# Two opening blocks made one, and statistics, totals and degrees regrouped around the edge counts

## What was changed

The two opening blocks become one, `opening`. The rows there get the scale of both normalisations in one step (r01, from two square roots); ScalarE turns the result twice, plain for the features' product (and undoes the second scale when it takes the product) and with gain and shift for the heads. The head rows, their squares and the plain rows are made on VectorE and ScalarE behind the bins. The bin sums on TensorE follow the second product, not the fourth; 40 scatters stand in this block and 120 in the attention, where it was 30, 30 and 100. Edge loads are issued ahead of the weights.

In the count block ScalarE clears the counts in two halves and writes the loops on the diagonal, instead of GpSimd and VectorE; the statistics come in two halves of five tiles; the counts are spread three groups to each of six output tiles, with none behind, and VectorE sums the counts under the last four output tiles. TensorE's degree matmuls, the root and the reciprocal end this block. In `gcn` the scaling of the rows comes first.

```diff
-SCATTERED = (30, 60, EC)
+        self.bins.count(dve)
+SCATTERED = (40, EC)
...
-                pool.memset(k.CT[:].rearrange("p t n -> p (t n)").bitcast(F32), 0.0).then_inc(zeroed, 1)
...
+                pe.wait_ge(totalled, NT)
+                pe.wait_ge(kept, 3 * EGROUPS)
+                for d in range(NT):
+                    mm = pe.matmul(k.PS[0:PT, 4, d:d + 1], wide[:, d * PT:(d + 1) * PT], k.ones[0:PT, 0:1],
+                                   start=True, stop=True)
+                mm.then_inc(degreed, 1)
...
+                def clear(i):
+                    tiles = slice(half * i, half * (i + 1))
+                    act.activation(k.CT[:, tiles, :], iota[:].rearrange("p (o n) -> p o n", o=1).to_broadcast([PT, half, N]),
+                                   ACT.Copy, scale=0.0).then_inc(zeroed, 1)
...
+                act.wait_ge(iotas, 1)
+                clear(0)
                 keep(0)
                 keep(1)
+                deviate(0)
+                clear(1)
+                act.wait_ge(zeroed, 2)
+                for t in range(NT):
+                    act.activation(k.CT[:, t, t * PT:(t + 1) * PT], k.ident[0:PT, 0:PT], ACT.Copy).then_inc(looped, 1)
+                deviate(1)
...
+                act.wait_ge(degreed, 1)
+                act.activation(root[:], k.PS[0:PT, 4, 0:NT], ACT.Sqrt).then_inc(rooted, 1)
...
+                def measure(i):
+                    for t in range(half * i, half * (i + 1)):
...
+                measure(0)
+                one_hots(2)
+                invert(0)
                 for t in range(3):
                     normalise(t)
-                dve.wait_ge(zeroed, 1)
-                for t in range(5):
+                measure(1)
+                dve.wait_ge(looped, NT)
+                add(0)
+                one_hots(3)
+                add(1)
+                normalise(3)
+                one_hots(4)
+                add(2)
+                normalise(4)
+                invert(1)
+                normalise(5)
+                for t in range(3, 5):
                     one_hots(2 + t)
                     add(t)
                     normalise(3 + t)
...
+                def total_up(*tiles):
+                    for i in tiles:
+                        if i > 1:
+                            dve.wait_ge(totalled, i - 1)
+                        dve.tensor_tensor(total, k.CT[:, 0, :] if i == 1 else total, k.CT[:, i, :], ALU.add).then_inc(totalled, 1)
...
+                take(NT - 5)
+                dve.wait_ge(added, EGROUPS)
+                total_up(1, 2, 3)
+                take(NT - 4)
+                total_up(4, 5, 6)
+                take(NT - 3)
+                total_up(7, 8, 9)
+                dve.wait_ge(totalled, NT - 1)
+                dve.tensor_copy(wide, total).then_inc(totalled, 1)
+                take(NT - 2)
                 take(NT - 1)
...
-DOWN_COUNTS = tuple(range(25 + 2 * t, 27 + 2 * t) for t in range(7)) + tuple(range(39 + t, 40 + t) for t in range(3))
+DOWN_COUNTS = tuple(range(25 + 3 * t, min(28 + 3 * t, EGROUPS)) for t in range(6)) + ((),) * 4
...
+SQUARES = {5: (0, 1), 6: (2, 3), 7: (4, 5), 8: (6, 7), 9: (8, 9)}
...
+def opening(nc, k, a):
...
+                edges.load(sp)
+                sp.dma_start(W[:], chunks_of(a["L0_gnn_W"])).then_inc(weights, 16)
...
+                edges.clear(sp)
+                for i in range(NT // 2):
+                    sp.wait_ge(taken, 2 * i + 2)
+                    send(sp, rows_of(k.features)[:, 2 * i:2 * i + 2, :], HS[:, 2 * (i % 2):2 * (i % 2) + 2, :], kept[i % 2])
...
+                pool.memset(k.HV[:, :, :, DH0:DH0 + 1], 1.0).then_inc(ones, 1)
+                pool.wait_ge(edges.cleared, BOTH)
+                pool.wait_ge(edges.bins.positioned, 1)
+                scatter_edges(pool, k, 0)
...
+                def features(t):
+                    if t == 0:
+                        pe.wait_ge(weights, 16)
+                    pe.wait_ge(stored, t + 1)
+                    if t >= 2:
+                        pe.wait_ge(taken, t - 1)
+                    for h in range(2):
+                        for c in range(KD):
+                            mm = pe.matmul(pair(t)[:, h, :], F[:, t % 2, c, :], W[:, c, h * HALF:(h + 1) * HALF],
+                                           start=(c == 0), stop=(c == KD - 1))
+                    mm.then_inc(made, 1)
+                for t in range(NT):
+                    pe.wait_ge(normal, t + 1)
+                    if t >= 1:
+                        pe.wait_ge(stored, t)
+                    for c in range(KD):
+                        mm = pe.transpose(k.PS[:, c // 3, (c % 3) * PT:(c % 3 + 1) * PT],
+                                          k.XN[:, t, c * 128:(c + 1) * 128], k.ident[0:PT, 0:PT])
+                    mm.then_inc(turned, 1)
+                    if t >= 1:
+                        features(t - 1)
+                    if t == 2:
+                        edges.bins.tensor(pe)
...
+                features(NT - 1)
...
+                def take(t):
+                    act.wait_ge(made, t + 1)
+                    if t >= 4 and t % 2 == 0:
+                        act.wait_ge(kept[t // 2 % 2], BOTH * (t // 4))
+                    act.activation(halves(HS[:, t % 4, :]), pair(t), ACT.Copy, scale=std1[:, t:t + 1]).then_inc(taken, 1)
+                act.wait_ge(aggregated, NT)
+                act.activation(col(std0[:]), mv[:, :, 1:2], ACT.Sqrt, bias=k.ln_eps[0:PT, :]).then_inc(root0, 1)
+                act.wait_ge(small, 3)
+                act.activation(std1[:], r01[:], ACT.Sqrt, bias=k.ln_eps[0:PT, :]).then_inc(root1, 1)
+                act.wait_ge(folds, 32)
+                act.wait_ge(root1, 1)
+                for t in range(NT):
+                    act.wait_ge(turned, t + 1)
+                    if t >= 2:
+                        act.wait_ge(made, t - 1)
+                    act.activation(F[:, t % 2].rearrange("p (a b) n -> p a b n", a=2),
+                                   k.PS[:, 0:2, 0:3 * PT].rearrange("p a (b n) -> p a b n", b=3), ACT.Copy)
+                    for c in range(KD):
+                        ins = act.activation(k.FT[:, c, t * PT:(t + 1) * PT],
+                                             k.PS[:, c // 3, (c % 3) * PT:(c % 3 + 1) * PT],
+                                             ACT.Identity, bias=gc[:, 1, c:c + 1], scale=gc[:, 0, c:c + 1])
+                    ins.then_inc(stored, 1)
+                    if t >= 1:
+                        take(t - 1)
+                    for i in SQUARES.get(t, ()):
+                        act.wait_ge(rows, i + 1)
+                        if i >= 2:
+                            act.wait_ge(summed, i - 1)
+                        act.activation(by_head(squares[:, i % 2, :]), k.HV[:, i, :, 0:DH0], ACT.Square).then_inc(squared, 1)
+                take(NT - 1)
...
+                def heads(t):
+                    dve.tensor_tensor(k.HV[:, t, :, 0:DH0], by_head(k.XN[:, t, :]), by_head(gb[:, 0, :]), ALU.mult)\
+                        .then_inc(gained, 1)
+                    dve.wait_ge(gained, t + 1)
+                    dve.tensor_tensor(k.HV[:, t, :, 0:DH0], k.HV[:, t, :, 0:DH0], by_head(gb[:, 1, :]), ALU.add)\
+                        .then_inc(rows, 1)
+                def plain_rows(t):
+                    dve.wait_ge(turned, t + 1)
+                    dve.wait_ge(gained, t + 1)
+                    dve.tensor_scalar(k.XN[:, t, :], k.X[:, t, :], mv[:, t, 0:1], r0[:, t:t + 1],
+                                      ALU.subtract, ALU.mult).then_inc(plain, 1)
+                def sums(t):
+                    dve.wait_ge(squared, t + 1)
+                    dve.tensor_reduce(k.DG[:, t, :], by_head(squares[:, t % 2, :]), AX.X, ALU.add).then_inc(summed, 1)
...
+                for t in range(NT):
+                    dve.tensor_scalar(k.XN[:, t, :], k.X[:, t, :], mv[:, t, 0:1], r01[:, t:t + 1],
+                                      ALU.subtract, ALU.mult).then_inc(normal, 1)
+                edges.vector(dve)
+                dve.wait_ge(normal, NT)
+                dve.wait_ge(affine, 2 * BOTH)
+                heads(0)
+                edges.bins.put(dve)
+                edges.bins.owners(dve)
+                dve.memset(k.proj[:], 0.0).then_inc(copied, 1)
+                for t in range(1, 7):
+                    heads(t)
+                for t in range(7, NT):
+                    heads(t)
+                    sums(t - 7)
...
+                for t in range(NT - 7, NT):
+                    sums(t)
+                    plain_rows(t - (NT - 7))
+                for t in range(7, NT):
+                    plain_rows(t)
...
-                act.wait_ge(looped, NT)
                 open_block(0)
-                open_block(1)
-                act.wait_ge(degreed, 1)
-                act.activation(root[:], k.PS[0:PT, 7, 0:NT], ACT.Sqrt).then_inc(rooted, 1)
-                act.wait_ge(inverted, 1)
                 act.wait_ge(k.features_back, BOTH)
```

(164 more changed lines are left out.)

71 lines of the change are left out of this document (14 added, 57 removed).

## The program it belongs to

```python
xn = _layernorm(x, axis=-1)
x = x + _L0_gnn_ref(xn, edge_index, L0_gnn_W, L0_gnn_b) + _L0_mix_ref(xn[None], ...)[0]
...
def _L0_gnn_ref(x, edge_index, W, b):
    loops = jnp.arange(n); row, col = [src, loops], [dst, loops]
    deg = segment_sum(ones, col); dinv = where(deg > 0, rsqrt(deg), 0.0)
    h = x @ W
    return segment_sum(h[row] * (dinv[row] * dinv[col])[:, None], col) + b
def _L0_mix_ref(x, ...):                     # 12 heads of 64
    h = _layernorm(x, ln1_g, ln1_b)
    q_p, k_p = softmax features of h per head; attn = q_p (k_p^T h) / (q_p . sum k_p)
    x = x + attn
    return x + gelu(_layernorm(x, ln2_g, ln2_b) @ W1 + b1) @ W2 + b2
```

## Baseline

| | |
|---|---|
| time, median of 3 runs | 2032.86 us (2030.47 to 2035.85) |
| the profiled execution: time, span | 2027.97 us, 2026.2 us |
| busy: PE, DVE, ACT, POOL | 1682.8, 981.3, 623.2, 388.4 us |
| from one scatter to the next while VectorE is idle (74 to 116 us) | 1.49 us |
| PE busy in 0 to 118, 118 to 160, 160 to 400, 400 to 437, 437 to 580 us | 87.57, 11.93, 213.98, 18.80, 133.99 us |
| DVE busy in the same stretches | 39.22, 35.29, 124.29, 35.88, 136.10 us |
| one tile's six turns and its product on PE, from tile to tile | 8.4 us |
| the degree matmuls (L797) | 4.36 us |

### One profiled run, no edit

One profiled execution on the slowest core, in us unless ns is written; L12 is line 12 of the kernel. 1 busy time (PEld: TensorE's weight loads), 2 busy tenths in 40 slices (PEclk: granted clock), 3 DMA queues, 4 the chain that ended last, 5 costly groups with the idle time before them and its releaser, 6 DMA issues. The chain is left out here.

```text
span 2026.2 us, 19290 instructions
## 1 busy us (share of the span) xinstructions
PE 1682.8 (83%) x6454; PEld 1025.6 (51%) x6455; DVE 981.3 (48%) x1959; ACT 623.2 (31%) x1142; POOL 388.4 (19%) x322
## 2 busy tenths in 40 slices
PE   5936999779896999499993599999897884789598
PEld 3624666446564555266662366555552232556365
DVE  5264555499995122311114421113687996556232
ACT  1116555355332111011110242001325773432111
POOL 0477774100000000144431000200000000000254
PEclk9967999989997999699997799999897996689699
DMA  5110001010201222744445600000300000034564
GB/s 143 46 34 2 2 2 3 23 41 1 71 6 63 93 93 76 236 119 128 126 123 128 205 1 0 0 1 0 109 0 1 1 1 11 3 123 152 165 175 128
DMA packets 87814, 133.42 MB, mean 66 GB/s; under 512 B 47504, under 2 KB 59768, under 8 KB 87484
## 3 DMA queue, kind: packets, MB, share of 16 engines
q1 hardware_dynamic: 52822, 84.73, 14.2%
q0 software_dynamic: 34912, 47.66, 9.1%
HBM read 101.80 MB, written 34.03 MB: 67 GB/s over the span
## 5 line engine op out<-in xcount | busy, mean ns | idle before, releaser
L477 POOL DMA_INDIRECT edge_list<-KEY,EPOS x160 | 198.2, 1239 | 126.4 <-issue 122.0
L1625 POOL DMA_INDIRECT moe_ring<-normal_rows,LT x40 | 48.5, 1213 | 670.7 <-DVE LT L1568 624.3
L1687 PE MATMUL PS<-moe_W,moe_ring 128*125 x480 | 165.6, 496 | 3.0 <-ACT moe_ring L1749 3.0
L1709 PE MATMUL PS<-moe_W,moe_ring 128*125 x480 | 161.7, 487 | 2.1 <-ACT moe_ring L1759 2.1
L2389 PE MATMUL PS<-lin_W,FT_layer 128*125 128x384 f32 x480 | 157.0, 490 | 5.0 <-PEq L2270 2.5
L541 PE MATMUL PS<-dst_hot,src_hot 125*125 125x500 bf16 (+1 forms) x630 | 122.4, 352 | 24.7 <-DVE dst_hot L644 24.7
L808 PE MATMUL PS<-XN_layer,gcn_block 125*125 125x384 f32 x400 | 135.7, 496 | 1.3 <-DVE XN_layer L871 1.3
L2389 PEld LDWEIGHTS PS<-lin_W,FT_layer 128*125 128x125 f32 x480 | 90.7, 189 | 71.3 <-issue 4.9
L1687 PEld LDWEIGHTS PS<-moe_W,moe_ring 128*125 128x125 f32 x480 | 88.7, 192 | 60.2 <-issue 7.6
L1807 DVE TENSOR_TENSOR moe_ring<-PS,moe_ring 125x768 f32<-125x768 f32 x40 | 38.3, 958 | 162.7 <-PE PS L1709 162.7
L541 PEld LDWEIGHTS PS<-dst_hot,src_hot 125*125 125x125 bf16 x630 | 83.3, 141 | 65.5 <-DVE dst_hot L644 27.4
(11 more groups left out here) (350 smaller groups left out, 2789.6 us busy)
## 6 DMA issues: line engine op xcount, KB each, us to landing
moe_W<-in_L_ffn_w_fc SPq DMA_DIRECT2D x8, 1152.0 KB, 7.8
moe_W<-in_L_ffn_w_proj SPq DMA_DIRECT2D x8, 1152.0 KB, 14.4
moe_W<-in_L_ffn_W SPq DMA_DIRECT2D x8, 1152.0 KB, 11.3
lin_W<-in_L_mix_w_qkv SPq DMA_DIRECT2D x3, 2304.0 KB, 22.6
normal_rows<-moe_rt_Z SPq DMA_DIRECT2D x20, 336.0 KB
moe_sum_YG<-y_rows SPq DMA_DIRECT2D x10, 672.0 KB
X<-in_x SPq DMA_DIRECT2D x5, 672.0 KB
gcn_features<-HS_made SPq DMA_DIRECT2D x5, 672.0 KB
```

Of the source, the lines that this page charges most:

```text
L477: pool.indirect_dma_start(out=k.edge_list, out_offset=bass.IndirectOffsetOnAxis(ap=k.EPOS[:, c:c + 1], axis=0), in_=k.KEY[:, c:c + 1], in_ ...
L1625: pool.indirect_dma_start(out=XG[:, g % 2, :], out_offset=None, in_=k.rows_dram, in_offset=bass.IndirectOffsetOnAxis(ap=LT[:, g:g + 1], ax ...
L1687: mm = pe.matmul(k.PS[0:PT, 2 + j % 2, 0:F0], XT[:, c, :], W1[:, bass.ds(e, 1), c, :].rearrange("p o n -> p (o n)"), start=(c == 0), stop= ...
L1709: mm = pe.matmul(k.PS[0:PT, 5 + h, 0:HALF], GT[:, c, :], W2[:, bass.ds(e, 1), c, h * HALF:(h + 1) * HALF].rearrange("p o n -> p (o n)"), s ...
```

## A guess before measuring

Three stretches bound differently: TensorE's feature products set the opening's pace, scatters its new end, VectorE limits the count block, and serial work follows the output tiles. 46 + 5 - 2 + 12 = 61 us off 2032.86 gives 1972 us, range 1953 to 1992.

## Timing with the edit

| | before | changed |
|---|---|---|
| time, median (4 runs each) | 2033.36 us (2030.47 to 2035.85) | 1971.26 us (1970.29 to 1976.34) |
| the profiled execution: time, span | 2027.97, 2026.2 us | 1976.34, 1974.5 us |

The ratio is 0.97 with a 95% interval of 0.9679 to 0.9721: 62.1 us faster by the medians, where 61 were forecast. The profiled execution of the changed kernel was its slowest: behind the first aggregation matmul, where the change moves only a few small instructions, it took 1383.3 us, against 1374.5 us in the profile of before and 1373.9 to 1380.9 in those of the experiments.

A forecast was written before the change was run, and what follows sets the result against it.

The forecast's parts named there:

- The opening: Start to attention: second layernorm block dissolves into the first; attention block at 127 instead of 173.63, 46 us saved.
- the forecast 124: End of the merged opening: 40 scatters, starting at 58 us, end at 124 us.
- about 15 us sooner: Opening: scatters start about 15 us earlier than 72.46, say at 58, because bin sums come two tiles sooner.
- 1.65: Opening: mixed time per scatter in us, between 1.98 beside busy VectorE and 1.49 alone.
- VectorE beside GpSimd: Count block: VectorE's second split, 5.45 us beside GpSimd's 5.42 us clear, should be short without it; 5 us saved.
- The output tiles: Count block: three count groups per output tile make VectorE the limit there; 2 us lost.
- The tail: Last output tile to first aggregation matmul: 21 us of loops, totals and degrees before; 12 us saved.
- The totals: Tail: the totals go under the last output tiles.
- The degree matmuls: Tail: 4.36 us that stay serial, then a block boundary, router load and its transposes, about 4 us.
- The attention: Attention block: the 120 scatters left should still end inside it.

## Review

### Why the prediction was right

The forecast was 1972 us, 61 saved; the kernel took 1971.26, 62.1 saved. The main cause is the removal of the second opening block: the attention starts at 128.18 us instead of 173.63, 45.45 of the 60.5 us that the stages show. With the new opening alone, on the count block and aggregation of before, the kernel took 1986.27 us, 47 below its runs of before; with all but the opening, 2014.57, 19 below, of which the stages show 14.5.

**The opening (forecast 46, measured 45.45).** The mechanism was right: the forecast said that the scatters on GpSimd, not the products, would end the merged block; the last scatter ended at 125.82 us, the take of the last product at 118.32. With 30 of them there instead of 40 the attention started 4.8 us earlier (123.39), and with the write of the last features no longer waited for as well, 2.4 us behind the take of the last product. Three sizes in the step were off and in part cancelled: the last scatter ended 1.8 us behind the forecast 124. The scatters began at 60.96 us, not 58. The forecast had the bin sums, and the scatters with them, about 15 us sooner; they came 11.5 sooner (the sums at 49.69 instead of 61.17), because the first product began at 31.80 and not at 25.95. Of these 5.85 us, 1.7 lie ahead of the first tile's turns, most of it the second square root; 0.8 are ScalarE's wait for the gain and the shift before its first copy; 3.3 are the seven copies that ScalarE makes of the first tile from one pair of PSUM banks, with the second tile's turns behind them, all ahead of the product. With the product put ahead of those turns and the plain copy alone waited for, it began at 28.50, but a stall further on then made the scatters later, not earlier. They ran at 1.57 us each, (122.19 - 60.96) / 39, not 1.65. And the 40th came 2.43 us behind the 39th where others come 0.30 behind.

**VectorE beside GpSimd (forecast 5, measured 4.8).** VectorE's second split took 5.45 us beside GpSimd's 5.42 us clear and 0.25 beside ScalarE's clear of 5.41. With only the clear put back on GpSimd, the split was 5.45 again and the stretch up to the output tiles 4.6 us longer. The Trainium skill's page "SBUF — State Buffer", section "Who interferes with whom", says that when VectorE runs in one of its two-port modes, it or GpSimd, whoever issues first, gets the pair of ports that the two share for the whole instruction, and the other is fully blocked. The traces agree as far as the blocking goes, the split starting 0.09 us behind the clear and ending 0.12 us behind it; no run here shows the mode or the ports. One such pair is left in both kernels: VectorE's first split takes 1.29 us beside GpSimd's index row (IOTA) of 1.18.

**The output tiles (forecast 2 lost, measured 5.0).** This is the step that failed in size, the term of the sum for three count groups to a tile; that VectorE would be the limit there was right. What TensorE waited for in the output stretch, before and after (us in total, times, the longest):

```profile
PE PS L541 <- DVE dst_hot L644: 4.7, 1, 4.7
```

```profile
PE PS L544 <- DVE dst_hot L672: 7.9, 6, 4.7
```

Each tile with three groups makes TensorE wait 0.64 us for VectorE's one-hot rows, five times in all: 3.2 of the 5.0 us. The rest is TensorE's own busy time, 87.28 us instead of 85.38; the granted clock of the stretch was 0.96 instead of 0.98 (0.50, or 1.2 GHz, from 492.7 to 499.6 us, where before it was 0.50 from 544.8 to 548.2; both begin within the one wait of 4.7 us). The clock is worth about half of that: with only the clear put back on GpSimd the same code of the stretch ran at 0.98 and took 93.7 us, 0.9 less than 94.6. The last 1 us stays open. VectorE has the room elsewhere: behind the last count it is busy for 12.39 us of TensorE's 19.30. With the 17 groups over seven tiles instead of six the waits fell by 1.3 us, and the stretch took 92.5 us at 0.98, 1.2 less than those 93.7. So all that the clear gave is spent here, and the count block to its last output tile is as long as before (232.0 against 231.8 us).

**The tail (forecast 12, measured 15.3).** The totals do fit under the last tiles. The degree matmuls were entered at 4.36 us, as they run before, behind the last tile's add. They took 2.24 us and began 0.20 us before that add. Before, TensorE had been idle for 10.75 us ahead of them and they ran at a granted clock of 0.50; now they follow the output tiles without a break, at 1.00. The windows of before and of the changed kernel around them (behind the busy times of the five engines: granted clock, 0.50 for 1.2 GHz and 1.00 for 2.4, then DMA share and GB/s):

```profile
646.00:650.50 4.50, 4.36 (x20) 4.27 (x20) 0.03 (x1) 0.02 (x1) 0.00 (x0) 0.50 0.38 72
```

```profile
585.00:587.40 2.40, 2.34 (x21) 2.15 (x19) 0.96 (x1) 0.02 (x1) 0.00 (x0) 1.00 0.00 0
```

The two errors, 3 us too good for the tiles and 3.3 too poor for the tail, cancel: the total was nearer than its terms.

**The attention.** It takes 225.1 to 226.1 us in the profiles with 100, with 120 and with 130 scatters beside it, and no cost of their number is seen there, as assumed.

### What to carry to other kernels

A block with little work for its busiest engine is worth merging into a neighbour that has idle engines; its price is whatever ends the merged block, so list every chain that must land there (here the scatters, then the last write) and move each out in turn: 10 scatters fewer brought the attention 4.8 us sooner, and with the write waited for one block later as well the kernel took 1964.09 us. Work moved under a stage that two engines share is free only where the one that runs it has the room at that moment; packing the other work closer to make that room unbalanced the stage, and TensorE waited 3.2 us more for VectorE. A small chain taken over from a stretch in which TensorE stood idle should be priced at both of its clock levels.

### What the runs showed that was not expected

- In every trace a scatter is late after 39 in a row without a block's end between them: 2.3 to 3.1 us instead of 0.30 (before: the 100th and the 139th; with 40 in the opening: the 40th, then the 80th, 119th and 158th; with 30: the 70th, 109th and 148th). With 39 in the opening no scatter was late there and the attention started 2.4 us earlier; but GpSimd then came to the block's end 3.2 us behind its last scatter, where it was 2.6 with 30 and 1.5 with 40. The cause was not tried.
- A scatter takes 1.56 us beside VectorE's additions and multiplications of two tiles, against 1.19 alone.
- The write of the last feature rows landed 3.5 us after its issue with 40 and with 39 scatters, the last of them running beside it, and 3.4 us after with 30, where none did: the scatters did not delay it.
- TensorE's granted clock in the output stretch was not the same from profile to profile, 0.96 or 0.98 with the same code in it; with the counts over seven tiles the last output tile came 229.4 us after the block's start at 0.98 and 230.7 at 0.96.
- Behind the first aggregation matmul, where the kernels are the same but for a few small instructions, twelve profiles took 1373.9 to 1383.3 us. Gains of 2 us could only be read from the stages.
